# A new order of side work in two attentions, merged triangle products, and repeats behind the score maxima

## What was changed

The two tables `AT` of `keep_max` get new values, odd half slots among them. In the causal attention the two triangle blocks of a bank are written by one product with a strided output instead of two products. `prepare_top` is issued ahead of `fill` instead of behind it.

```diff
         if causal:
-            AT = {"rt": 2, "rT": 4, "minus1": 2, "turn1": 6, "take1": 8, "oT1": 6, "qkv": 10, "raw": 10, "ot": 14,
-                  "y": 14, "minus0": 20, "turns": 18, "kT": 22, "qT": 18, "yt": 20, "yT": 22, "oT0": 28, "proj": 26,
-                  "turn0": 28, "take0": 28, "x": 24, "stats": 8, "aggr": 14, "rstd": 24, "r": 24, "newton": 4,
-                  "unit": 18, "wn": 26, "hi": 6, "lo": 6, "sq": 20, "ss": 6, "affine": 26, "root": 30}
+            AT = {"rt": 1, "rT": 3, "minus1": 1, "turn1": 7, "take1": 7, "oT1": 6, "qkv": 9, "raw": 10, "ot": 14,
+                  "y": 13, "minus0": 23, "turns": 16, "kT": 19, "qT": 19, "yt": 23, "yT": 24, "oT0": 27, "proj": 27,
+                  "turn0": 28, "take0": 28, "x": 25, "stats": 8, "aggr": 12, "rstd": 22, "r": 23, "newton": 30,
+                  "unit": 6, "wn": 10, "hi": 7, "lo": 8, "sq": 24, "ss": 21, "affine": 27, "root": 29}
         else:
-            AT = {"rt": 2, "rT": 4, "minus1": 2, "turn1": 6, "take1": 8, "oT1": 6, "qkv": 8, "raw": 8, "ot": 14,
-                  "y": 12, "minus0": 22, "turns": 16, "kT": 18, "qT": 16, "yt": 22, "yT": 22, "oT0": 24, "proj": 24,
-                  "turn0": 24, "take0": 28, "x": 26, "stats": 18, "aggr": 20, "rstd": 22, "r": 22, "newton": 0,
-                  "unit": 0, "wn": 0, "hi": 6, "lo": 0, "sq": 12, "ss": 14, "affine": 14, "root": 20}
+            AT = {"rt": 1, "rT": 0, "minus1": 0, "turn1": 5, "take1": 6, "oT1": 6, "qkv": 9, "raw": 8, "ot": 12,
+                  "y": 14, "minus0": 20, "turns": 17, "kT": 18, "qT": 16, "yt": 23, "yT": 23, "oT0": 27, "proj": 24,
+                  "turn0": 26, "take0": 28, "x": 24, "stats": 7, "aggr": 9, "rstd": 19, "r": 22, "newton": 0,
+                  "unit": 0, "wn": 1, "hi": 4, "lo": 15, "sq": 19, "ss": 15, "affine": 23, "root": 23}
...
                 if causal:
                     for i in range(2):
-                        for at in (0, 2):
-                            last = pe.matmul(bank[:, i, at * P:(at + 1) * P], lhsT=identb[:, :], rhs=trib[:, :],
-                                             start=False, stop=True, skip_group_check=True)
+                        blocks = bank[:, i, :].rearrange("p (k n) -> p k n", n=P)[:, 0:3:2, :]
+                        last = pe.matmul(blocks, lhsT=identb[:, :], rhs=trib[:, :].unsqueeze(1).broadcast_to([P, NT, P]),
+                                         start=False, stop=True, skip_group_check=True)
                 last.then_inc(s["top"], 1)
...
                         if b or h >= EARLY:
                             scores(b, h // 2)
+                        if b + 1 < B:
+                            prepare_top(b + 1, h // 2)
                         if b >= (LAST_UNIT + 3 if causal else 2):
                             fill(b, h)
-                        if b + 1 < B:
-                            prepare_top(b + 1, h // 2)
                     if not odd:
                         group(b, h)
```

## The computation

```python
# fifth layer (a1, "second attention"): causal
scores = jnp.where(causal[None, None], scores, -jnp.inf)
weights = jax.nn.softmax(scores, axis=-1)
y = jnp.einsum('bhts,bhsd->bhtd', weights, v)
y = y.transpose(0, 2, 1, 3).reshape(B, T, C)
return y @ Wo + bo

# seventh layer (a2, "third attention"): q and k are normed per head, no mask
q = _rmsnorm(q, wq)
k = _rmsnorm(k, wk)
attn = jnp.einsum('bqhd,bkhd->bhqk', qf, kf)
attn = jax.nn.softmax(attn, axis=-1)
z = jnp.einsum('bhqk,bkhd->bqhd', attn, vf).astype(x.dtype)
z = z.reshape(b, s, d)
return z @ Wo.T + bo
```

## Baseline

| | |
|---|---|
| median of three runs | 1930.74 us (1927.56 to 1934.33) |
| profiled execution: time, span | 1926.72 us, 1924.8 us |
| mean granted TensorE clock | 0.928 |
| PE / DVE / ACT / POOL busy over the span | 85% / 67% / 64% / 59% |

### One profiled run, no edit

One profiled execution on the slowest core, in us unless ns is written; L12 is line 12 of the kernel. 1 busy time (PEld: TensorE's weight loads), 2 busy tenths in 40 slices (PEclk: granted clock), 3 DMA queues, 4 the chain that ended last, 5 costly groups with the idle time before them and its releaser, 6 DMA issues. The chain is left out here.

```text
span 1924.8 us, 45893 instructions
## 1 busy us (share of the span) xinstructions
PE 1638.5 (85%) x14528; PEld 1124.4 (58%) x14528; DVE 1285.7 (67%) x4240; ACT 1223.5 (64%) x2906; POOL 1131.8 (59%) x1995
## 2 busy tenths in 40 slices
PE   4989999778969997886999897999578888889984
PEld 3678888664434443443565455899234443459974
DVE  3479999456736663676888863656578888746554
ACT  2368888535638886553666556788257675667762
POOL 3159999433646663465767586353576763743574
PEclk9989999898979998897999898999589997979997
DMA  6654000000020000000000001354000000114444
GB/s 147 114 175 117 22 2 2 1 1 1 1 56 2 2 2 1 1 1 1 2 2 2 3 30 50 108 140 126 7 19 14 13 4 3 33 44 109 123 118 124
DMA packets 110964, 82.91 MB, mean 43 GB/s; under 512 B 16826, under 2 KB 101803, under 8 KB 110604
## 3 DMA queue, kind: packets, MB, share of 16 engines
q1 hardware_dynamic: 102316, 62.73, 13.1%
q0 software_dynamic: 8416, 17.29, 2.9%
HBM read 51.45 MB, written 31.12 MB: 43 GB/s over the span
## 5 line engine op out<-in xcount | busy, mean ns | idle before, releaser
L2219 ACT ACTIVATE a2prob<-PS 128x512 f32<-128x512 f32 x256 | 146.5, 598 | 82.8 <-PE PS L1944 82.1
L1689 DVE TENSOR_REDUCE a2mx<-PS 128x4 f32<-128x1024 f32 x128 | 155.7, 1218 | 29.0 <-PE PS L1920 28.3
L2219 ACT ACTIVATE a1prob<-PS 128x384 f32<-128x384 f32 x256 | 117.0, 494 | 86.7 <-PE PS L1944 85.8
L1689 DVE TENSOR_REDUCE a1mx<-PS 128x6 f32<-128x768 f32 x128 | 121.7, 952 | 34.7 <-PE PS L1927 33.5
L2222 ACT ACTIVATE a0prob<-PS 128x1024 f32<-128x1024 f32 x128 | 128.5, 1023 | 20.4 <-PE PS L1944 19.5
L1506 POOL TENSOR_SCALAR_AFFINE_SELECT a1prob<-a1prob 128x256 f32<-128x256 f32 x256 | 97.4, 408 | 54.6 <-ACT a1prob L2219 53.8
L2772 POOL DMA_INDIRECT gy<-rows_out,pos x64 | 61.1, 954 | 59.5 <-issue 16.8
L2928 PE MATMUL PS<-k_W2e,m1bhid 128*128 x624 | 85.2, 280 | 12.5 <-DVE m1byo L2816 12.2
L83 PE MATMUL PS<-identb,parts 128*128 128x128 bf16 x1024 | 79.6, 225 | 17.4 <-DVE a2y L1716 6.5
L2917 PE MATMUL PS<-m1bxT,m1bw 128*128 128x128 f32 x624 | 87.4, 285 | 5.8 <-ACT m1bxT L2960 4.8
L2917 PE MATMUL PS<-m1axT,m1aw 128*128 128x128 f32 x624 | 86.7, 283 | 4.8 <-ACT m1axT L2960 3.9
(11 more groups left out here) (538 smaller groups left out, 5060.2 us busy)
## 6 DMA issues: line engine op xcount, KB each, us to landing
cv_im<-turned SPq DMA_DIRECT2D x48, 129.0 KB, 4.3
m1awr<-expert_rows SPq DMA_DIRECT2D x77, 66.0 KB
m1bwr<-expert_rows SPq DMA_DIRECT2D x77, 66.0 KB
rows_in<-la_blank SPq DMA_DIRECT2D x78, 64.0 KB, 1.6
rows_out<-m1ayo SPq DMA_DIRECT2D x38, 128.0 KB
m1axin<-rows_in SPq DMA_DIRECT2D x35, 128.0 KB
rows_marked<-in_blank_rows SPq DMA_DIRECT2D x39, 65.0 KB, 2.3
m1bxin<-rows_marked SPq DMA_DIRECT2D x19, 130.0 KB
```

Of the source, the lines that this page charges most:

```text
L1689: v.tensor_reduce(mx[:, 2 * j:2 * j + 2, :], bank[:, :, 0:SEG * seg_len].rearrange("p h (s n) -> p h s n", n=seg_len), AX.X, ALU.max).then ...
L2219: act.activation(prob[:, h % RING, 0:n_prob], SB[(b * NH + h) % NSB][:, 0:n_prob], ACT.Exp, scale=scale).then_inc(s["exp"], 1)
```

## Forecast, written ahead of the run

TensorE was taken to bound both stages, with a loop through VectorE. Gains of 19 to 20 us at most, half taken back by waits for maxima, against 8 us for the projection, half hidden: net 9 less, 1922 us, range 1906 to 1938.

## Timing with the edit

Faster: a run takes 1.5% less time than it did.

| | before | after |
|---|---|---|
| median of four runs each | 1931.66 us | 1903.20 us (1901.96 to 1906.35) |
| ratio, 95% interval | | 0.985 (0.9831 to 0.9869) |
| span of the profiled execution | 1924.8 us | 1900.1 us |
| mean granted TensorE clock | 0.928 | 0.927 |

The change makes the kernel about 28 us faster. The mean granted clock is the same. The first lines of the page after: TensorE is busy 13.9 us less than in the page before (1638.5 us, with 256 instructions more), and the rest of the 24.7 us between the spans is idle time of it; the busy time of the other engines moves by under 3 us each.

A forecast was written before the change was run, and what follows sets the result against it.

The forecast's parts named there:

- most new places change nothing, because an engine only knows its order: Both attentions: most new places in the table were taken to change nothing, as an engine only knows its order; no gain counted.
- half of the gains are taken back by the waits for maxima, which the change leaves: Waits for maxima, 27.7 us in the third attention, would stay and take back half of 19 to 20 us at most.
- TensorE's waits as gains: ScalarE copies the negated maxima one exponential earlier; the second qkv product had waited 5.1 and 6.2 us; about 7 us back.
- Merged triangle products: Second attention: two products of 256 columns take about 0.21 us, not 0.24 for four of 128; 128 times, about 4 us.
- The projection's wait in the second attention: It must wait for an exponential and the yT copy: perhaps 0.5 us in 16 blocks, 8 us lost, half hidden.
- The repeats: About 50 repeats of 0.36 us, 18 us in all, overlap VectorE's reduction behind the maxima's products; 4 us counted as gain.
- the waits for qT: Second attention: the turn of y goes behind the prob products, so TensorE's waits for qT, 4.6 us, go.

## Review

### Why the prediction was wrong

**The forecast and the outcome.** The forecast was 9 us faster, 1922 us, with 1906 as its lower end; measured were 1903.2 us against 1931.7, 28 us faster. The direction was right and the size missed by a factor of three. The main cause of the measured outcome: in the third attention, GpSimd stood behind VectorE for 38.0 us between 1400 and 1700 us, 20.5 for row statistics and 17.5 for sums of squares; 0.7 is left after. So q and k were ready late, and VectorE stood 10.1 us for them between 1390 and 1690, where 1.8 are left after. With eight of the new places of this norm work put into the kernel before and nothing else, it took 1921.0 us, 10 less, and VectorE's wait was 1.6 us. With all nine places of it put back in the changed kernel (statistics, squares, their sums and scaling, rstd, the root, the scaling of k and the remainder of the cast), and everything else changed, the kernel took 1926.5 us, and VectorE's wait was back with 12.4 us; 23 of the 28 us were gone. So the norm work is worth between 10 us alone and 23 in company with the rest.

**The step that failed: "most new places change nothing, because an engine only knows its order".** The forecast put the new places of the norm work on VectorE and GpSimd at nothing, and gave no reason for them; it looked for changed order on TensorE and ScalarE alone. On VectorE the statistics of the third attention moved from behind the copy of qT to ahead of the middle maxima, 11 half slots earlier, and on GpSimd the norm of later rows (L1445) came to stand ahead of the scaling of the sums of squares (L1469). These are true changes of order. GpSimd was busy 75% of one of the steadier blocks (14.90 of 19.87 us), so it seems to have room. But VectorE waits in its own order for q and k from GpSimd (1.59 us in one block), the maxima stand behind that wait, and TensorE waits for the maxima (1.29 us in the same block). The second step that failed is "half of the gains are taken back by the waits for maxima, which the change leaves": that wait, 27.7 us, fell to 14.9. The norm work alone brought it from 28.4 to 18.6 us between 1390 and 1690, so it was partly the far end of this chain. But its length is no measure of time: with TensorE's two places alone it fell to 15.6 and the time stayed. The sum was not added up right either: 19.6 us of gains, less half, less the 4 us of the projection that stay, is 6 us and not 9.

The Trainium skill, "PSUM — Partial Sum Buffer", section "Engine vs sequencer instructions", says that the queues of ScalarE, VectorE and GpSimd are strict FIFO and that matmuls keep program order. The traces agree: with the statistics late in the new order, GpSimd stood 6.48 us in one block, until 1539.02, and scaled the sums of squares behind it at 1542.67, though VectorE had finished them at 1535.21.

**TensorE's waits as gains.** The forecast took back about 7 us for the negated maxima, by one exponential less ahead of their copy. The wait did go (6.2 us to none in the third attention, 5.1 to none in the second). In the second attention that brought nothing that can be measured: its new table and merged products alone gave a ratio of 0.9996. In the third no run moved this wait alone. With ScalarE's four places put back in the changed kernel it returned with 7.2 us, and the kernel took 1911.7 us, 8 more; these are four places at once and the clock was lower in the trace, so the worth of the wait stays open. That a wait on TensorE is not worth its length another run shows: with only TensorE's two new places in the third attention, its wait for y fell from 16.6 to 3.7 us and the time stayed (ratio 1.0002, interval 0.9986 to 1.0018). Only in the company of the early norm work do these two places seem to pay, about 7 us, and the intervals overlap.

**Merged triangle products.** Forecast: 4 us over the second attention. Its steady pairs of blocks went from 33.46 to 33.33 us, and the table and the products together gave a ratio of 0.9996 (0.9980 to 1.0012). Four products of 128 columns took 0.24 us from start to start, two of 256 took 0.23 (1090.79 to 1091.02), so the 0.03 us of the forecast were 0.01, and 128 times that is 1.3 us. The Trainium skill, "TensorE: Matmul & The Clock Gate", section "Wait — 56ns, not 53.3ns?", gives the columns over 2.4 GHz plus about 2.5 ns for each warm matmul; as an estimate from that page, two products fewer save 5 ns, and the trace's 10 ns agrees as far as times rounded to 10 ns can.

**The projection's wait in the second attention.** Forecast: 8 us lost, half of it hidden. The wait came, 5.1 us in nine blocks, and 0.45 us of it in one, between rows that start at 1010.85 and 1011.69 in the changed kernel:

```profile
1010.59 0.33 PE L1920 MATMUL PS<-a1kT,a1qT 24*128 24x128 bf16 x4
1010.85 0.39 PE L1927 MATMUL PS<-trib,identb 128*128 128x256 bf16 x2
1011.69 0.57 PE L2000 MATMUL PS<-k_a_wo,a1yT 128*128 128x128 f32 x3 [0.45 <-ACT a1yT L2235]
```

The steady blocks did not grow, so it was either hidden in whole or paid for by what went at the same time, as the waits for qT (4.6 us, now 1.0); no run parts the two.

**The repeats.** Forecast: 4 us. Alone the move gave 6 us by the medians and 3.5 by the ratio (0.9982, interval 0.9965 to 0.9999), and taken out of the whole change it cost 9 (1911.7 us). The 4 us lie within what the move is worth alone and are half of what it is worth in company. The mechanism, a repeat that runs under VectorE's reduction instead of ahead of it, fits VectorE's wait for the products of the score maxima, 21.6 us in the changed kernel and 30.9 with the repeats back in front.

**The parts do not add.** Alone they gave 10 (norm work), 0 (TensorE), 6 (repeats) and 0 us (second attention), 16 in all; ScalarE's places were not timed alone. Taken out of the whole change one at a time, the norm work, the repeats, ScalarE's places and TensorE's cost 23, 9, 8 and 7 us, 47 in all. The whole is 28. Halving the gains for limits that remain, as the forecast did, treats them as rivals. Here most parts were worth more in company than alone, as far as these intervals tell. Two neighbouring steady blocks of the third attention, from the 9th to the 11th copy of qT (VectorE makes one in each block) and at the full granted clock in each of these traces, took 38.38 us in the kernel before, 37.04 with the norm work alone, 36.54 with the whole change less the repeats' place, 35.96 with it less TensorE's places, and 35.29 with the whole.

### What to carry to other kernels

Before idle time on a half-busy engine is called free, follow one of its long waits to the engine that consumes its next result: if that consumer waits in order ahead of work for the critical engine, the wait can set the pace. When a table of places changes, write down the order on every engine, before and after, and look first at what moved across a wait. Test a part both alone and taken out of the whole; TensorE's order was worth 0 us alone and 7 taken out, the norm work 10 and 23.

### What the runs showed of the hardware that was not expected

The same code on TensorE ran at another granted clock from one profile to the next (1.00 is 2.4 GHz and 0.50 is 1.2 GHz). The block of the second attention with the routing choice, alike in the changed kernel and in the two with TensorE's or ScalarE's places of the third attention put back, took 21.27, 24.00 and 24.00 us; in four other kernels with the new table of the second attention it took 21.20 to 21.30 three times and 23.81 once. Windows over it in the changed kernel and in the one with ScalarE's places back (busy time with the number of instructions of TensorE, its weight loads, VectorE, ScalarE and GpSimd; then the granted clock, the DMA share and GB/s):

```profile
1077.23:1098.50 21.27, 17.19 (x203) 9.44 (x202) 19.06 (x60) 10.92 (x25) 10.70 (x23) 0.92 0.01 2
```

```profile
1075.07:1099.07 24.00, 20.11 (x203) 10.46 (x203) 19.35 (x59) 11.02 (x25) 10.68 (x23) 0.79 0.01 2
```

In both, TensorE had waited 3.10 us for the routing's sums, and the granted clock fell to 0.50 within half a microsecond of the end of that wait. It stayed there for about 3 us in the changed kernel and about 10 us in the other. So some 2.7 us of one block come or go with how long the low level lasted. In the kernel before and in three variants of it with the old table, the same block took 24.81 to 24.93 us at 0.79. A gain of 3.5 us in this block, which the two traces alone show, is therefore for the larger part the clock's; whether the new order makes the short stretch likelier (four of seven profiles, none of four with the old table) is not settled; the second attention's part alone, timed over ten runs, agrees with that.
